# First network: layer 0's result turned through DRAM and VectorE's 32x32 blocks instead of on TensorE

## What was changed

- The result of layer 0 is no longer turned on TensorE. SyncE stores each of its four tiles to a DRAM buffer `mid` when it is scaled, and the group is read back into `XB` as blocks of 32x32, by four DMAs: two issued by SyncE, two by ScalarE, all after the four stores have landed. VectorE transposes the blocks of `XB` into `F`.
- ScalarE and VectorE make the high and low parts from `F` instead of from PSUM. The jobs "T" leave the ring of banks.
- In each instance the combine of the instance before comes after two score projections (`LEAD`), where it was three.
- VectorE masks one half of the scores ahead of the transposes and the other half behind them. The order of some other jobs on ScalarE, VectorE, GpSimd and SyncE changes with this.
- `F` is now used for both the turned `x` and the turned result, so the loads of `x_t` come later. `XB` shares its storage with the staging buffers of the weights, of which two are filled later at the end of the network.

```diff
+    LEAD = 2
+    BLOCK = 32
     def plan():
 ...
-            order += [("N", l, g, i) for i in range(KC)]
+            order += [("N", l, g, i) for i in range(LEAD)]
             order += [("C", pl, pg, t) for t in range(GT)]
-            order += [("N", l, g, i) for i in range(KC, 2 * KC)]
-            order += [("H", l, g, t) for t in range(GT - 1)]
-            order += [("T", nl, ng, c) for c in range(KC)] if nl else []
-            order += [("H", l, g, GT - 1)]
+            order += [("N", l, g, i) for i in range(LEAD, 2 * KC)]
+            order += [("H", l, g, t) for t in range(GT)]
 ...
+        ybg = mid.rearrange("(g r i) (c q j) -> g q i c r j", r=GT * P // BLOCK, i=BLOCK, q=P // BLOCK, j=BLOCK)
 ...
+        def load_blocks(engine, it, g, part):
+            engine.wait_ge(y_out, (it * PAIR + g + 1) * (GT * 16))
+            for q in part:
+                rows = XB[q * BLOCK:(q + 1) * BLOCK, :, :].rearrange("i c (r j) -> i c r j", j=BLOCK)
+                engine.dma_start(rows, ybg[g][q]).then_inc(xb_in, 16)
+        QUARTERS = P // BLOCK
 ...
         @block.sync
+            def turn(it, g):
+                for t in range(GT):
+                    sp.wait_ge(o_ready, (it * PAIR + g) * GT + (t + 1))
+                    sp.dma_start(yg[g][:, t], O[g][:, t, :]).then_inc(y_out, 16)
+                load_blocks(sp, it, g, range(0, QUARTERS // 2))
 ...
         @block.tensor
-            def head(it, l, g):
-                pe.wait_ge(o_ready, it * PAIR + g + 1)
-                for c in range(KC):
-                    ps = start(("T", l, g, c), it)
-                    for t in range(GT):
-                        last = pe.transpose(ps[:, t * P:(t + 1) * P], O[g][:, t, c * P:(c + 1) * P], ident[:, :])
-                    last.then_inc(bank_full, 1)
 ...
                         else:
-                            pe.wait_ge(drained, jobs.drained(("T", l, g, k), it))
+                            pe.wait_ge(t_lo, (it * PAIR + g) * KC + k + 1)
 ...
         @block.scalar
                 for c in range(KC):
-                    act.activation(HT[g][0][:, c, :], bank[jobs.bank_of[name]][:, :], ACT.Relu).then_inc(ht_hi, 1)
+                    act.wait_ge(xt_made, (it * PAIR + g) * KC + c + 1)
+                    act.activation(HT[g][0][:, c, :], F[:, c, :], ACT.Relu).then_inc(ht_hi, 1)
 ...
                     split_h(it, l, g, 0)
                     split_h(it, l, g, 1)
+                    if nl:
+                        act.wait_ge(xt_made, (it * PAIR + ng) * KC)
+                        load_blocks(act, it, ng, range(QUARTERS // 2, QUARTERS))
 ...
                     exps(it, l, g)
-                    split_h(it, l, g, 2)
                     if nl:
                         split_t(it, nl, ng)
                     split_p(it, l, g)
+                    split_h(it, l, g, 2)
                     split_h(it, l, g, 3)
 ...
         @block.vector
+            def turn(it, l, g):
+                dve.wait_ge(xb_in, (it * PAIR + g + 1) * (QUARTERS * 16))
+                if g == 0:
+                    dve.wait_ge(xt_lo, (it * PAIR + 2) * KC)
+                else:
+                    dve.wait_ge(t_lo, (it * PAIR + g) * KC)
+                for c in range(KC):
+                    dve.transpose(F[:, c, :], XB[:, c, :]).then_inc(xt_made, 1)
 ...
-                    dve.scalar_tensor_tensor(lo, ps[:, :], 0.0, hi, ALU.max, ALU.subtract).then_inc(drained, 1)
+                    dve.scalar_tensor_tensor(lo, F[:, c, :], 0.0, hi, ALU.max, ALU.subtract).then_inc(t_lo, 1)
 ...
-                    mask_scores(it, l, g)
-                    add_bias(it, l, g, 2)
+                    mask_scores(it, l, g, range(0, 1))
+                    if nl:
+                        turn(it, nl, ng)
+                    mask_scores(it, l, g, range(1, 2))
                     if nl:
                         split_t(it, nl, ng)
+                    add_bias(it, l, g, 2)
```

More of the change, by code:

```diff
@@ L119, in __init__, with network0 @@
         self.all_stored = (STEPS + 1) * 16
-def network0(nc, core, x, x_t, adj, adj_t, w_left, w_right, w_lin_t, b_lin, ln_a, ln_b, out):
+def network0(nc, core, x, x_t, adj, adj_t, w_left, w_right, w_lin_t, b_lin, ln_a, ln_b, mid, out):
+    LEAD = 2
+    BLOCK = 32
     def plan():
@@ L130, in plan @@
             pl, pg = divmod((k - 1) % INST, PAIR)
-            nl, ng = following(k)
-            order += [("N", l, g, i) for i in range(KC)]
+            order += [("N", l, g, i) for i in range(LEAD)]
             order += [("C", pl, pg, t) for t in range(GT)]
-            order += [("N", l, g, i) for i in range(KC, 2 * KC)]
-            order += [("H", l, g, t) for t in range(GT - 1)]
-            order += [("T", nl, ng, c) for c in range(KC)] if nl else []
-            order += [("H", l, g, GT - 1)]
+            order += [("N", l, g, i) for i in range(LEAD, 2 * KC)]
+            order += [("H", l, g, t) for t in range(GT)]
         return order
@@ L173, in network0 @@
         scratch, scratch2 = sb("scratch", [P, 8]), sb("scratch2", [P, 4, GT])
-        raw = [sb(f"raw{i}", [P, KC, D]) for i in range(4)]
+        RAW = 4
+        staging = sb("staging", [P, RAW * KC * D])
+        raw = [staging[:, i * KC * D:(i + 1) * KC * D].rearrange("p (k h) -> p k h", k=KC) for i in range(RAW)]
+        XB = staging[:, 0:KC * GT * P].rearrange("p (c n) -> p c n", c=KC)
         stage = [r[:, :, :] for r in raw] + [o[:, 0:KC, :] for o in O]
@@ L184, in network0 @@
         ht_hi, n_hi = sem("ht_hi"), sem("n_hi")
+        y_out, xb_in, xt_made, t_lo = sem("y_out"), sem("xb_in"), sem("xt_made"), sem("t_lo")
         u_full, u_masked, u_added = sem("u_full"), sem("u_masked"), sem("u_added")
@@ L196, in network0 @@
         og = out.rearrange("(g t p) d -> g p t d", p=P, t=GT)
+        yg = mid.rearrange("(g t p) d -> g p t d", p=P, t=GT)
+        ybg = mid.rearrange("(g r i) (c q j) -> g q i c r j", r=GT * P // BLOCK, i=BLOCK, q=P // BLOCK, j=BLOCK)
         ag = adj.rearrange("(g t q) j i -> g q j t i", q=2, t=GT)
@@ L212, in next_weight @@
             def next_weight(i):
-                sp.dma_start(raw[i % len(raw)][:, :, :], core.next_mats[i][0].rearrange("(k p) h -> p k h", p=P)).then_inc(core.next_w_in[i], 16)
+                sp.dma_start(raw[(i + 2) % RAW][:, :, :], core.next_mats[i][0].rearrange("(k p) h -> p k h", p=P)).then_inc(core.next_w_in[i], 16)
             def blocks(dst, src, sem):
@@ L251, in _ @@
                 load_x(0, g)
-            for i in range(len(raw)):
-                sp.wait_ge(w_lo, (i + 1) * KC)
+            for i in range(2):
+                sp.wait_ge(w_lo, (i + 3) * KC)
                 next_weight(i)
+            def turn(it, g):
[3 more added lines that the diff above has]
+                load_blocks(sp, it, g, range(0, QUARTERS // 2))
             def step(it):
@@ L259, in step @@
                 blocks(A[0], ag[(it + 1) * PAIR], a_in[0])
-                for c in range(KC):
-                    sp.wait_ge(xt_lo, (it * PAIR + 1) * KC + c + 1)
-                    load_x_t(it + 1, 0, c)
                 sp.wait_ge(a_free[1], it + 1)
                 blocks(A[1], ag[(it + 1) * PAIR + 1], a_in[1])
+                turn(it, 0)
+                turn(it, 1)
                 sp.wait_ge(p_done, it * (2 * INST) + 2 * INST)
                 blocks(AT[0], atg[(it + 1) * PAIR], a_in[0])
-                sp.wait_ge(x_free[0], it + 1)
-                load_x(it + 1, 0)
+                for c in range(KC):
+                    sp.wait_ge(t_lo, (it * PAIR + 1) * KC + c + 1)
+                    load_x_t(it + 1, 0, c)
                 for c in range(KC):
@@ L272, in step @@
                     load_x_t(it + 1, 1, c)
-                store(it, 0)
+                sp.wait_ge(x_free[0], it + 1)
+                load_x(it + 1, 0)
                 sp.wait_ge(p_done, it * (2 * INST) + 2 * INST + 2)
                 blocks(AT[1], atg[(it + 1) * PAIR + 1], a_in[1])
+                store(it, 0)
                 sp.wait_ge(x_free[1], it + 1)
@@ L283, in _ @@
             blocks(A[0], atg[0], core.next_a_in)
-            for i in range(len(raw), len(core.next_mats)):
-                sp.wait_ge(core.next_w_lo, i - len(raw) + 1)
+            for g in range(PAIR):
+                turn(STEPS - 1, g)
+            sp.wait_ge(xt_made, STEPS * PAIR * KC)
+            for i in range(2, RAW):
+                next_weight(i)
+            for i in range(RAW, len(core.next_mats)):
+                sp.wait_ge(core.next_w_lo, i - RAW + 1)
                 next_weight(i)
@@ L370, in body @@
                     l, g = divmod(k, PAIR)
-                    nl, ng = following(k)
                     none_before = first and k == 0
-                    for i in range(KC):
-                        project_scores(it, l, g, i, GT if none_before and i == KC - 1 else 0)
+                    for i in range(LEAD):
+                        project_scores(it, l, g, i, GT if none_before and i == LEAD - 1 else 0)
```

(78 more changed lines are left out.)

## The computation

```python
# first network, h: 128 graphs x 64 nodes x 384 features; temper = sqrt(384)
adj_tri = jnp.triu(adj, k=1)
diag_mask = jnp.triu(adj, k=0) - adj_tri
h = hidden_state
for l in range(2):
    m_left = jnp.einsum('bsh,oh->bso', h, W_left[l])
    m_right = jnp.einsum('bsh,oh->bso', h, W_right[l])
    u_left = jnp.einsum('bih,bjh->bij', h, m_left) / temper
    u_right = jnp.einsum('bih,bjh->bij', h, m_right) / temper
    u = u_left * adj_tri + u_left * diag_mask + u_right * jnp.swapaxes(adj_tri, 1, 2)
    delta_exp_u = jnp.exp(u) * adj
    attention = delta_exp_u / (jnp.sum(delta_exp_u, axis=2, keepdims=True) + 1e-10)
    h_lin = jnp.einsum('bsh,oh->bso', h, W_lin[l]) + b_lin[l]
    ctx = jnp.matmul(attention, h_lin)
    h = jax.nn.relu(_layer_norm(ctx, ln_a[l], ln_b[l]))
# then x = layernorm(x + h), and the second network on x
```

## Where the time went without the edit

| | |
|---|---|
| time, median of 3 runs | 1724.5 us (1723.56 to 1725.6) |
| profiled execution | 1723.51 us, span 1721.8 us |
| PE busy | 1680.1 us (98%) |
| PEld (weight loads) busy | 1599.3 us (93%) |
| DVE busy | 1307.8 us (76%) |
| ACT busy | 723.4 us (42%) |
| POOL busy | 933.5 us (54%) |
| DMA queue q1 | 91.25 MB, 19.1% of 16 engines' span |
| granted TensorE clock, mean | 0.99 |

### Profiler output for the unedited kernel

One profiled execution on the slowest core, in us unless ns is written; L12 is line 12 of the kernel. 1 busy time (PEld: TensorE's weight loads), 2 busy tenths in 40 slices (PEclk: granted clock), 3 DMA queues, 4 the chain that ended last, 5 costly groups with the idle time before them and its releaser, 6 DMA issues. The chain is left out here.

```text
span 1721.8 us, 31190 instructions
## 1 busy us (share of the span) xinstructions
PE 1680.1 (98%) x9758; PEld 1599.3 (93%) x9758; DVE 1307.8 (76%) x3062; ACT 723.4 (42%) x1654; POOL 933.5 (54%) x965
## 2 busy tenths in 40 slices
PE   9999999999999999999799999999999999999994
PEld 7989989999999999999699999999999999999994
DVE  5676775866767676775678887988888888888877
ACT  4243343334334333343344444544454454454442
POOL 5354454535435344444465756657566665656743
PEclk9999999999999999999899999999999999999997
DMA  8012120211202112120331130311303013130201
GB/s 264 12 62 62 41 83 3 76 43 40 82 3 82 40 58 61 40 62 26 86 82 20 56 62 19 79 18 55 61 25 87 4 55 61 37 79 2 72 1 37
DMA packets 167287, 91.94 MB, mean 53 GB/s; under 512 B 121664, under 2 KB 161088, under 8 KB 167232
## 3 DMA queue, kind: packets, MB, share of 16 engines
q1 hardware_dynamic: 167232, 91.25, 19.1%
HBM read 66.06 MB, written 25.17 MB: 53 GB/s over the span
## 5 line engine op out<-in xcount | busy, mean ns | idle before, releaser
L1005 PE MATMUL core_bank<-core_w,n_ht 128*128 128x384 f32 x3456 | 619.8, 336 | 2.8 <-DVE n_hb L1311 2.8
L1005 PEld LDWEIGHTS core_bank<-core_w,n_ht 128*128 128x128 f32 x3456 | 600.4, 188 | 3.1 <-DVE n_hb L1311 3.1
L331 PE MATMUL core_bank<-n_ht,core_w 128*128 128x512 f32 x1728 | 407.4, 392 | 1.1 <-DVE core_w L611 1.1
L331 PEld LDWEIGHTS core_bank<-n_ht,core_w 128*128 128x128 f32 x1728 | 325.2, 189 | 67.5 <-POOL n_ht L517 1.8
L1190 POOL TENSOR_TENSOR n_hl<-n_hb,n_hl 128x384 fp32r<-128x384 f32 x256 | 271.6, 1083 | 75.1 <-ACT n_hl L1108 75.1
L555 POOL TENSOR_TENSOR n_hl<-n_hb,n_hl 128x384 fp32r<-128x384 f32 x128 | 119.6, 945 | 207.2 <-ACT n_hl L441 207.2
L652 DVE TENSOR_TENSOR n_n<-core_bank,n_n 128x512 fp32r<-128x512 f32 x192 | 131.8, 688 | 113.2 <-ACT n_n L425 111.8
L354 PE MATMUL core_bank<-core_w,n_ht 128*128 128x384 f32 x1152 | 215.4, 337 | 0.0
L1108 ACT ACTIVATE n_hl<-n_hb 128x384 fp32r<-128x384 f32 x256 | 128.2, 521 | 203.7 <-DVE n_hb L1311 201.8
L425 ACT ACTIVATE n_n<-core_bank 128x512 fp32r<-128x512 f32 x192 | 114.3, 596 | 231.7 <-PE core_bank L331 231.7
L354 PEld LDWEIGHTS core_bank<-core_w,n_ht 128*128 128x128 f32 x1152 | 200.0, 188 | 2.5
(11 more groups left out here) (124 smaller groups left out, 2371.5 us busy)
## 6 DMA issues: line engine op xcount, KB each, us to landing
n_f<-in_x_t SPq DMA_DIRECT2D x48, 256.0 KB, 4.1
core_x<-in_x SPq DMA_DIRECT2D x16, 768.0 KB, 4.6
x<-core_o SPq DMA_DIRECT2D x16, 768.0 KB, 3.7
core_x<-x SPq DMA_DIRECT2D x16, 768.0 KB, 4.5
out<-core_o SPq DMA_DIRECT2D x16, 768.0 KB, 3.6
n_xb<-x SPq DMA_DIRECT2D x60, 192.0 KB, 4.0
core_a<-in_adj SPq DMA_DIRECT2D x32, 64.0 KB, 3.0
n_at<-in_adj_t SPq DMA_DIRECT2D x32, 64.0 KB, 3.0
```

The costliest lines, as they stand in the source:

```text
L331: last = pe.matmul(ps[:, :], lhsT=W[l][side][a][:, k, c * P:(c + 1) * P], rhs=HT[g][b][:, k, :], start=(k == 0 and j == 0), stop=(k == KC ...
L1005: last = pe.matmul(ps[:, 0:D], lhsT=HT[g][:, a, c, t * P:(t + 1) * P], rhs=W[l][m][b][:, c, :], start=(c == 0 and j == 0), stop=(c == KC - ...
```

## A guess before measuring

TensorE was taken to bound the first network; a wait of about 4.3 us, less the transposes' 1.47, makes each instance 2.8 us longer, sixteen times 45 us, so 1724.5 + 45 gives 1769 us, range 1742 to 1786.

## Measured

The edit cost 4.9% of the run time.

The changed kernel took 1809.28 us (median of 4 runs, 1807.84 to 1809.46), where the kernel before took 1724.82 us beside it. The ratio is 1.0489, with a 95% interval from 1.047 to 1.0507: 4.9% slower. The spans of the two profiled executions are 1807.3 and 1721.8 us, 85.5 us apart.

The account below looks back on a forecast made before the run.

Parts of the forecast that it names:

- what bounds, and that the gain isn't reached: First network: TensorE, never idle between 130 and 700 us, bounds it; 23.5 us gained only if the replacing work is hidden.
- the removed transposes: TensorE, 16 instances: 12 transposes taken away in each, 1.47 us each time, 23.5 us in all.
- the chain's length: From the end of ScalarE's split of "H" 1 to TensorE's start: 10.2 us needed, against 5.9 us available.
- The predicted wait of 4.3 us: TensorE, each instance needing the turned result: waits about 4.3 us, making the instance 2.8 us longer than before.
- ScalarE's late half of the loads: ScalarE issues half the block loads only after its split of "H" 1; two issues and the last landing take 5.0 us.
- TensorE's pace after the wait: TensorE's score projections once the turned result arrives: no slowdown charged, a term put at nothing.
- The predicted 45 us: First network: 2.8 us longer per instance, sixteen times, 45 us added to 1724.5 us.
- The way to the other side: Quicker load landing, overlapping work: TensorE waits only 0.4 us, 1.1 us gained per instance, about 1707 us; faster: chance 0.08.

## Afterwards

### Why the prediction was right in its direction and wrong in its size

It gave 1769 us, slower with a chance of 0.88, and the kernel took 1809.28 us, outside the range of 1742 to 1786.

**Main cause.** In the changed kernel the turned layer-0 result reaches TensorE too late, in 16 instances. Each time TensorE waits about 4.3 us (4.47 and 4.17 in one step), 68.7 us in all, and the two score projections behind the wait then run slower, with the granted clock at half for most of their time, which costs another 32.4 us. Two things stand in series ahead of the parts it waits for: the landing of the block loads (VectorE waited 3.57 us for it), and the second mask, GpSimd's sum and ScalarE's exponent behind the transposes. With the masks made first and nothing else changed, the kernel took 1744.96 us (1.3% over the kernel before, where the change costs 4.9%), and TensorE waited 1.2 to 2.5 us. With all block loads early, reading x and not the stored result, and the masks left as changed, TensorE waited 0.89 us wherever VectorE did not have to wait for the stores; that run took 1747.22 us, because in the first turning of most steps it did. With early loads, masks first and that wait moved out of the way, the kernel took 1726.36 us, 0.2% over. (The runs with early loads compute layer 1 on other data, at the same sizes.)

**Right: what bounds, and that the gain isn't reached.** TensorE had no idle time in the steady steps before, so each wait counts in full, and the removed transposes give back 1.34 us per instance, 21 us in all. The prediction took 1.47 us each.

**Right: the chain's length.** It was added up as 10.2 us from the end of ScalarE's split of the second linear projection's result: loads 5.0, transposes 1.9, mask to exponent 2.0, first parts 1.3. It took 10.5 us (397.54 to 408.04): 5.2 to the transposes' start, then 1.8, 1.9 and 1.6. The predicted wait of 4.3 us was measured.

**Right in size, but where it was hung isn't borne out: ScalarE's late half of the loads.** The prediction held ScalarE's place in its order responsible for the landing. With all four loads issued by SyncE, right behind the stores, the kernel took 1808.3 us, the same. In one turning the last load was then issued no sooner (397.7 us against 397.8); in the next it was issued 0.6 us sooner (428.9 against 429.5), and VectorE still went on at 434.24 us instead of 434.11. The transfer is long by itself: runs of 32 elements of fp32, 128 bytes, moved without a pause at 111 to 166 GB/s between 396 and 401 us, while the stores of the same data in rows of 1536 bytes ran at 337 GB/s. The direction differs too, but a load of as many bytes in rows of 1536 bytes, the kernel's own of x, lands 4.6 us after its issue, against 7.9 us from the first block load's issue to VectorE's start:

```profile
core_x<-in_x SPq DMA_DIRECT2D x16, 768.0 KB, 4.6
```

No run changed the length of the runs alone. The Trainium skill, DMA: Bandwidth & Descriptors, in its specifications, asks for at least 512 B in a transfer for the line rate; this trace agrees in direction.

**The step that failed: TensorE's pace after the wait.** The prediction charged only the wait, and let the work behind it run as before, a term put at nothing. But the two projections that follow took 6.34 and 5.79 us instead of 4.12, together 3.89 us in a step and 32.4 us over all sixteen. In the step read here the granted clock was at 0.50 for some 4.6 us behind the first wait, and for about 3.4 us behind the second, where it fell only after TensorE had started again. With TensorE kept busy by 36 useless transposes during the wait, the wait for the data stayed as long, the clock stayed at 1.00, the pair took 4.61 us, and the kernel took 1783.87 us: about 23 us are the clock's. Some 7 us more (0.49 and 0.36 us in a step, times eight) go with the pace at which VectorE makes the three low parts, 2.67 us for three where it was 1.89 when they were read from PSUM.

**Left out: the opening and the end.** Steady steps account for 80 of the 85.5 us between the spans. The opening costs 3.9 us before TensorE first waits for a turned result. The combine moved sooner by itself, with the transposes left on TensorE, made the opening 0.55 us longer (1723.28 us against 1722.69); what makes the rest wasn't isolated.

The sum over all sixteen instances, read from the trace: waits 68.7 us, slower pairs 32.4 (some 7 of them the parts' pace and the rest the clock), the removed transposes -21.4, the opening 3.9: 83.6 us, of the 85.4 us by which the second network starts later (933.23 us against 847.87). The 1.8 us left are not attributed. The predicted 45 us were the waits less the transposes, and these two come to 47.3 us by this sum.

**The way to the other side** wanted a wait of 0.4 us. With independent loads and the masks first the wait was 0.68 us and the slower pair took another 0.4, so even then nothing measurable was won: moving a transpose of 1.34 us from TensorE to a chain of ScalarE and VectorE ended in a chain that comes out just as long.

### What to carry to other kernels

When an engine that never waits is relieved of work, add up the whole chain that replaces it, from the last value it needs to the first instruction that can start, with every instruction that stands ahead in each engine's order: here 2 us from the mask to the exponent in between were worth more (some 62 us when moved) than the transposes (21 us). Then price what a new wait does to the work behind it, the clock first of all: in this kernel a wait of 4.3 us cost another 1.5 us through the clock. And before blaming the queue that issues a late load, look at the DMA share during it: here the transfer filled the time without a pause, and another place of issue changed nothing.

### What the runs showed of the hardware

- The clock's answer to a wait of nearly the same length differs. With the masks first, the rows of pairs of projections behind waits of 1.51 and 1.58 us were 4.73 us long, and behind one of 1.94 us 5.96 us. The granted clock stayed at 1.00 behind the wait of 1.58 us and was at 0.50 behind that of 1.94. So a wait's price there was not in proportion to its length. And in the changed kernel the clock fell once inside the wait and once half a microsecond after TensorE had started again.
- Splitting one transfer of 128-byte runs over two issuing queues or giving it to one made 0.04 us of difference (402.75 and 402.79); one queue took 4.18 us to issue four such loads, where two took 1.51 and 1.46 us for two each.
- VectorE's subtraction for a low part took 0.68 us on average when it read PSUM and 0.94 us when both inputs lay in SBUF. But the three of one turning took 0.92, 0.68 and 1.23 us: GpSimd was busy in the first 0.4 us of the first, idle until shortly before the end of the second, and busy all through the third. So it is slower beside GpSimd's work, and not by reading SBUF alone; GpSimd's own subtraction for the low part of the attention, which runs beside the third, took 1.87 us for two instead of 1.44. The Trainium skill, GPSIMD Engine Reference, in its specifications, says that GpSimd's SBUF interfaces are shared with VectorE, with contention when a VectorE instruction has two SBUF inputs; the trace agrees with that.
